# Two-modality cross attention on eight cores: the loads of the x and context rows move from SyncE's DMA queue to ScalarE's

## The chip, the cores and the metric

The kernel runs on the eight cores of one Trainium2 chip. Each core has its own engines: TensorE (PE, matrix products, with its weight loads as PEld), VectorE (DVE), ScalarE (ACT), GpSimd (POOL) and SyncE (SP), and 16 DMA engines that move data between HBM and the on-chip memory. A DMA is issued by an instruction on SyncE's or ScalarE's instruction stream, which puts it on that engine's DMA queue; the transfer itself then runs beside the engines. The batch of 16 is split into two batches per core, and every core holds its own copy of the weights. The metric is the device time of the slowest core in microseconds (us), as the median over runs.

## The reference

x has shape (16, 256, 512), the two contexts have shape (16, 256, 256). Each context attends from x with its own weights; the outputs are added to x, and a normalised linear layer with a residual follows.

```python
def _cma(x1, x2, ln1_g, ln1_b, ln2_g, ln2_b, Wq, bq, Wk, bk, Wv, bv, Wo, bo):
    e = Wq.shape[1]
    scale = e ** (-0.5)
    x1n = _ln(x1, ln1_g, ln1_b)
    x2n = _ln(x2, ln2_g, ln2_b)
    q = x1n @ Wq + bq
    k = x2n @ Wk + bk
    v = x2n @ Wv + bv
    attn = jax.nn.softmax(jnp.einsum('bqe,bke->bqk', q, k) * scale, axis=-1)
    ctx = jnp.einsum('bqk,bke->bqe', attn, v)
    return ctx @ Wo + bo
out_a = _cma(text, audio, ...)
out_v = _cma(text, video, ...)
output = out_a + out_v + text
residual = output
output = _ln(output, ln_g, ln_b) @ fc_W + fc_b
return output + residual
```

## The kernel before

Everything is in 32-bit floats. The kernel never forms q and k: for each modality m (0 is audio, 1 is video) it multiplies the query and key weights into one matrix M first, and the value and output weights into WA. Weights come packed: `qk0` and `qk1` are the key and query weights side by side, 512 rows of 770 floats, loaded in four quarters of 128 rows each (`qk[m][:, e, :]`, here called qk00 to qk03 and qk10 to qk13, 3,080 bytes per row). x is loaded by batch (x0, x1), 128 rows of 4,096 bytes each; a context (ctx0, ctx1) as 128 times two rows of 2,048 bytes. The small vectors (gains and shifts of the normalisations, `vec`) are 128 rows of 128 bytes.

The order on each engine is the order in which its block of the program is written; engines wait for each other through semaphores, and a DMA raises its semaphore when all of it has landed. SyncE's block (L215) issues, in this order, qk00, x0, qk01 to qk03, x1, qk10, qk11, ctx0, qk12, qk13, ctx1, then the biases, `vo` (value and output weights) and `fcW`, and later the stores. ScalarE's block (L521) issues the one DMA of `vec` and then works.

The front of the program on the other engines:

- TensorE (L464 and on): `warm_up`, eleven products of a tile of ones; `joined_weights(0, 0)` and `(0, 1)`, eight products that need qk00 and qk01; `turn_z1(0)`, eight transposes of x0's normalised rows; `joined_weights(0, 2)` and `(0, 3)`, which need qk02 and qk03; `project_batch(0, 0)` and `(1, 0)`, and so on with qk10 and the second batch.
- VectorE (L866 and on): two constants; `scaled_gains` (L863), which waits for `vec` and makes `g1s`; `x_moments(0)` (L723, L726), which waits for x0; `norm_x(0)` (L731), which waits for GpSimd's reciprocal root; then the low parts of z1T and M. `ctx_moments` (L737) comes much later.
- ScalarE: `bias_product(0, 0)` and `(0, 1)` (into `u_prod`), which need qk00 and qk01, then the high parts of z1T, `bias_product(0, 2)`, the high parts of M. Its first activation is preceded by a table load (ACT_TABLE_LOAD).

In the trace `z` stands for the tiles z1, z2 and y, and `in_ctx_dram` and `in_fside_BxSxS_dram` are the two contexts.

Of the kernel before, what the change touches and what calls it, by code (L numbers as in the profile page):

```python
# [32 lines left out]
def build(nc, a):  # L33

    B, S, D = a["x"].shape
# [3 lines left out]
    T = S // P  # L39
# [11 lines left out]
    x_rows = a["x"].rearrange("b (p t) d -> b p (t d)", t=T)  # L51
    out_rows = a["out"].rearrange("b (p t) d -> b p (t d)", t=T)
    ctx_rows = [a[n].rearrange("b (p t) d -> p b (t d)", t=T) for n in ("ctx_512", "fside_BxSxS_0")]

    def par(m, name):
        return a[f"L0_xattn_{MODS[m]}_{name}"]

    ctx = ExitStack()
    with ctx:
        def sb(name, shape, dt=F32, stack=ctx):  # L60
            return stack.enter_context(nc.sbuf_tensor(name, shape, dt))

        def sem(name):
            return ctx.enter_context(nc.semaphore(name))
# [29 lines left out]
        x_in = sb("x_in", [P, TILES, D])  # L94
        z2 = sb("z2", [P, 2, TILES, D2])
# [63 lines left out]
        x_loaded = [sem(f"x{b}_loaded") for b in range(B)]  # L159
        ctx_loaded = [sem(f"ctx{m}_loaded") for m in (0, 1)]  # L160
# [45 lines left out]
        def columns(n):  # L206

            if n < TILES - 1:
                return [(o_banks[n], slice(0, D))]
            return [(o_banks[n], slice(0, D // 2)), (y_banks[n], slice(D // 2, D))]  # L210
# [4 lines left out]
        @block.sync  # L215
        def _(sp):
            def load_qk(m, e):
                sp.dma_start(qk[m][:, e, :], a[f"qk{m}"][e * P:(e + 1) * P, :]).then_inc(qk_loaded[m][e], 16)

            def load_x(b):  # L220
                sp.dma_start(x_in[:, b * T:(b + 1) * T, :].rearrange("p t d -> p (t d)"),
                             x_rows[b]).then_inc(x_loaded[b], 16)

            def load_ctx(m):
                sp.dma_start(z2[:, m].rearrange("p (b t) d -> p b (t d)", b=B), ctx_rows[m]).then_inc(ctx_loaded[m], 16)

            def load_vo(m, h):
                half = slice(h * EC // 2, (h + 1) * EC // 2)
                sp.dma_start(vo[m][:, half, :],
                             a[f"vo{m}"].rearrange("(c p) n -> p c n", p=P)[:, half, :]).then_inc(vo_loaded[m][h], 16)  # L230

            def load_biases():

                sp.wait_ge(zeroed, 5)
                for m in (0, 1):
                    sp.dma_start(c_row[m:m + 1, :], par(m, "bo")[None, :]).then_inc(rows_loaded, 16)
                sp.dma_start(f_row[0:1, :], a["L0_xattn_fc_b"][None, :]).then_inc(rows_loaded, 16)

            def load_fc():
                sp.dma_start(fcW[:], a["L0_xattn_fc_W"].rearrange("(c p) n -> p c n", p=P)).then_inc(fc_loaded, 16)  # L240

            def store(n):
                b, t = divmod(n, T)
                for i, (_, cols) in enumerate(columns(n)):
                    sp.wait_ge(out_ready, n + i + 1)
                    sp.dma_start(out_rows[b, :, t * D + cols.start:t * D + cols.stop], y[:, n, cols]).then_inc(stored, 16)


            load_qk(0, 0)
            load_x(0)  # L250
            load_qk(0, 1)
            load_qk(0, 2)
            load_qk(0, 3)
            load_x(1)
            load_qk(1, 0)
            load_qk(1, 1)
            load_ctx(0)
            load_qk(1, 2)
            load_qk(1, 3)
            load_ctx(1)  # L260
            load_biases()
            load_vo(0, 0)
            load_vo(0, 1)
            load_vo(1, 0)
            load_vo(1, 1)
            load_fc()
            for n in range(4):
                store(n)
            sp.wait_ge(stored, 16 * (TILES + 1))
# [250 lines left out]

        @block.scalar  # L521
        def _(act):
            def load_vectors():
                act.dma_start(vec[:, 0:NVEC], a["vectors"]).then_inc(vec_loaded, 16)

            def copy(out, in_, **kw):
                return nc.scalar.activation(out, in_, ACT.Identity if "bias" in kw else ACT.Copy, **kw)  # L527

            def bias_product(m, e):

                act.wait_ge(qk_loaded[m][e], 16)
                if m:
                    act.wait_ge(u_sums, 2)
                copy(u_prod[:, DC + e, :], qk[m][:, e, 0:D2 + 1], scale=qk[m][:, e, BQ:BQ + 1]).then_inc(bias_products, 1)
# [86 lines left out]
                copy(yT_hi[:, n, :], y_banks[n][:]).then_inc(yt_hi, 1)  # L621


            load_vectors()
            bias_product(0, 0)
            bias_product(0, 1)
            for k in range(DC):
# [441 lines left out]
```

## Time and profile before

| | |
|---|---|
| time, median of three runs | 100.23 us (100.1 to 113.94) |
| profiled execution | 100.22 us |
| its span, slowest core | 98.3 us (core 5; the others 97.5 to 98.1) |
| TensorE busy | 92.5 us, 94% |
| VectorE busy | 59.3 us, 60% |
| ScalarE busy | 41.6 us, 42% |
| GpSimd busy | 29.8 us, 30% |
| SyncE's DMA queue (q1) | 4326 packets, 10.51 MB |
| ScalarE's DMA queue (q10) | 144 packets, 0.02 MB |

Busy time says how long an engine had an instruction in flight, as a share of the span. A landing is the time from the issue of a DMA to the end of its last part. The chain of waits follows the work that ended last back to its beginning, at each step to what released it. In the time line a row stands for a run of equal instructions (x8 for eight), with start and duration in us, and in brackets the idle time of the engine before it and what ended that. The trace has the executions of all eight cores; the page shows core 5, the slowest.

### The profile page before, as it was taken

How to read it: one execution, taken by the hardware profiler on the slowest of the kernel's cores; microseconds unless marked ns; L12 is line 12 of the kernel's file. 1: busy time of each engine (PE TensorE's matmuls, PEld its weight loads, DVE VectorE, ACT ScalarE, POOL GpSimd, SP SyncE). 2: the span in 40 equal slices, each digit the busy share in tenths (PEclk: the TensorE clock that was granted, in tenths of full speed). 3: DMA queues.
4: the chain of work that ended last, by engine and by line, in shares of the span. 5: the costliest groups of instructions: out<-in, count | busy, mean ns of one | idle time of the engine just before them, and what ended most of it. 6: DMA issues, size and time to landing. Idle time of an engine off the chain costs nothing.

```text
span 98.3 us, 1350 instructions; the slowest of 8 cores (97.5 to 98.3 us)
## 1 busy us (share of the span) xinstructions
PE 92.5 (94%) x452; PEld 73.0 (74%) x452; DVE 59.3 (60%) x128; ACT 41.6 (42%) x92; POOL 29.8 (30%) x44
## 2 busy tenths in 40 slices
PE   5993999998999999999999999999999999999990
PEld 5983688987978888765684646488878888788880
DVE  1006458595685899954329999996326656553331
ACT  5112259407088850047972996144532040642000
POOL 6001100496229192000000000001384993498000
DMA  0989989999999500000000000000000000011332
GB/s 16 299 210 324 283 262 306 331 380 299 301 348 298 208 1 0 0 7 0 0 0 0 0 0 0 0 0 0 7 0 0 0 0 0 0 54 56 113 122 92
DMA packets 4477, 10.62 MB, mean 108 GB/s; under 512 B 499, under 2 KB 755, under 8 KB 4470
## 3 DMA queue, kind: packets, MB, share of 16 engines
q1 hardware_dynamic: 4326, 10.51, 33.7%
q8 instruction: 4, 0.07, 0.3%
q10 hardware_dynamic: 144, 0.02, 0.1%
q14 instruction: 3, 0.02, 0.1%
HBM read 9.48 MB, written 1.05 MB: 107 GB/s over the span
## 4 chain that ended last, share of the span: by engine, by line
PE 79%; DVE 8%; DMA 7%; POOL 2%; issue 1%; ACT 0%; SPq 0%; POOLq 0%
PE prod L275 37%; PE turn L275 35%; DMA x_in<-in_x_dram 7%; DVE z1T L701 1%; DVE z L745 1%; DVE ctx_bn L737 1%; DVE x_bn L723 1%; PE turn L305 1%; PE turn L358 1%; POOL ctx_rstd L975 1%; DVE z L731 1%; PE prod L358 1%; PE prod L443 1%; PE prod L404 1%; PE turn L404 1%; PE turn L443 1%
## 5 line engine op out<-in xcount | busy, mean ns | idle before, releaser
L275 PE MATMUL prod<-qk 128*128 128x258 f32 x64 | 15.1, 384 | 1.5 <-DMA qk<-in_qk_dram 1.5
L275 PEld LDWEIGHTS prod<-qk 128*128 128x128 f32 x64 | 11.7, 190 | 3.3 <-DMA qk<-in_qk_dram 1.9
L275 PE MATMUL turn<-z1T,M 128*128 128x256 f32 (+1 forms) x72 | 12.3, 326 | 0.4 <-DVE z1T L701 0.4
L275 PEld LDWEIGHTS turn<-z1T,M 128*128 128x128 f32 x72 | 10.5, 188 | 1.8 <-issue 0.6
L954 POOL TENSOR_TENSOR row_parts<-c_row,row_parts 128x512 fp32r<-128x512 f32 x1 | 1.3, 1268 | 30.9 <-ACT row_parts L527 30.9
L957 POOL TENSOR_TENSOR u_prod<-u_prod 128x514 f32<-128x514 f32 x6 | 7.1, 1190 | 4.4 <-ACT u_prod L527 4.1
L275 PE MATMUL turn<-vo 128*128 128x512 f32 x16 | 7.3, 597 | 0.0
L527 ACT ACTIVATE z1T<-turn 128x256 fp32r<-128x256 f32 (+1 forms) x10 | 3.6, 433 | 8.4 <-PE turn L305 6.8
L275 PE MATMUL prod<-vo 128*128 128x512 f32 x16 | 7.2, 592 | 0.0
L527 ACT ACTIVATE u_prod<-qk 128x257 f32<-128x257 f32 x8 | 3.9, 522 | 6.0 <-DMA qk<-in_qk_dram 6.0
L275 PE MATMUL turn<-fc,M 128*128 128x512 f32 x24 | 6.1, 403 | 0.0
L795 DVE SCALAR_TENSOR_TENSOR c_row<-vo,c_row 128x512 f32<-128x512 f32 x8 | 6.0, 750 | 0.1
L275 PE MATMUL prod<-WA,z1T 128*128 128x512 f32 x24 | 6.0, 400 | 0.0
L701 DVE TENSOR_TENSOR z1T<-turn,z1T 128x256 fp32r<-128x256 f32 (+1 forms) x10 | 4.2, 472 | 3.0 <-ACT z1T L527 3.0
L275 PE MATMUL prod<-fc,M 128*128 128x256 f32 (+1 forms) x36 | 6.0, 320 | 0.0
L275 PE MATMUL turn<-WA,z1T 128*128 128x512 f32 x24 | 5.9, 395 | 0.0
L1008 POOL TENSOR_TENSOR x_in<-x_in,c_row 128x512 f32<-128x512 f32 x4 | 5.1, 1292 | 2.2 <-ACT c_row L527 2.2
L275 PE MATMUL turn<-ones 128*128 128x128 f32 x22 | 4.7, 404 | 1.1 <-DVE ones L856 1.1
L1013 POOL TENSOR_TENSOR z<-z,f_row 128x512 f32<-128x512 f32 x4 | 5.1, 1297 | 1.9 <-ACT f_row L527 1.9
L275 PEld LDWEIGHTS prod<-fc,M 128*128 128x128 f32 x36 | 5.1, 188 | 0.5
L275 PEld LDWEIGHTS turn<-WA,z1T 128*128 128x128 f32 x24 | 4.5, 188 | 1.1
L275 PEld LDWEIGHTS turn<-ones 128*128 128x128 f32 x22 | 4.5, 314 | 1.1 <-DVE ones L856 1.1
(119 smaller groups left out, 168.0 us busy)
## 6 DMA issues: line engine op xcount, KB each, us to landing
qk<-in_qk_dram SPq DMA_DIRECT2D x8, 385.0 KB, 10.5
vo<-in_vo_dram SPq DMA_DIRECT2D x4, 770.0 KB, 16.4
x_in<-in_x_dram SPq DMA_DIRECT2D x2, 512.0 KB, 8.5
fcW<-in_L_xattn_fc_W_dram SPq DMA_DIRECT2D x1, 1024.0 KB, 17.4
out_dram<-z SPq DMA_DIRECT2D x3, 256.0 KB, 2.1
z<-in_ctx_dram SPq DMA_DIRECT2D x1, 512.0 KB, 13.3
z<-in_fside_BxSxS_dram SPq DMA_DIRECT2D x1, 512.0 KB, 14.7
out_dram<-z SPq DMA_DIRECT2D x2, 128.0 KB, 1.7
```

The source lines that it names most:

```text
L275: return nc.tensor.matmul(out, l, r, start=start, stop=stop)
L305: last = nc.tensor.transpose(z1T_banks[k][:, n * P:(n + 1) * P], z1[:, n, k * P:(k + 1) * P], ident[:])
L358: last = nc.tensor.transpose(z2T_banks[k][:, n * P:(n + 1) * P], z2[:, m, n, j * P:(j + 1) * P], ident[:])
L404: last = nc.tensor.transpose(s_banks[k][:, kt * S + t * P:kt * S + (t + 1) * P], probs[:, k, t, kt * P:(kt + 1) * P], ident[:])
L443: last = nc.tensor.transpose(y_banks[n][:, c * P:(c + 1) * P], yn[:, n, c * P:(c + 1) * P], ident[:])
L527: return nc.scalar.activation(out, in_, ACT.Identity if "bias" in kw else ACT.Copy, **kw)
L701: return nc.vector.tensor_tensor(out, in_, h.bitcast(F32), ALU.subtract)
L795: nc.vector.scalar_tensor_tensor(c_row[:], vo[m][:, e, KW:], vo[m][:, e, BV:BV + 1], c_row[:], ALU.mult, ALU.add).then_inc(c_parts, 1)
L954: return nc.gpsimd.tensor_tensor(out, in_, h.bitcast(F32), ALU.subtract)
L957: return nc.gpsimd.tensor_tensor(out, a, b, ALU.add)
L1008: nc.gpsimd.tensor_tensor(x_in[:, n, :], x_in[:, n, :], c_row[:], ALU.add).then_inc(res_ready, 1)
L1013: nc.gpsimd.tensor_tensor(y[:, n, :], y[:, n, :], f_row[:], ALU.add).then_inc(yf_ready, 1)
```

## The change

The functions `load_x` and `load_ctx` move from SyncE's block to ScalarE's, and their calls with them. On ScalarE the order is x0, `vec`, x1, ctx0, ctx1. What is loaded, into which tile, and who waits for it stay as they were.

```diff
@@ SyncE's block
             load_qk(0, 0)
-            load_x(0)
             load_qk(0, 1)
             load_qk(0, 2)
             load_qk(0, 3)
-            load_x(1)
             load_qk(1, 0)
             load_qk(1, 1)
-            load_ctx(0)
             load_qk(1, 2)
             load_qk(1, 3)
-            load_ctx(1)
             load_biases()
@@ ScalarE's block
+            def load_x(b):
+                act.dma_start(x_in[:, b * T:(b + 1) * T, :].rearrange("p t d -> p (t d)"),
+                             x_rows[b]).then_inc(x_loaded[b], 16)
+
+            def load_ctx(m):
+                act.dma_start(z2[:, m].rearrange("p (b t) d -> p b (t d)", b=B), ctx_rows[m]).then_inc(ctx_loaded[m], 16)
+
...
+            load_x(0)
             load_vectors()
+            load_x(1)
+            load_ctx(0)
+            load_ctx(1)
             bias_product(0, 0)
             bias_product(0, 1)
```

SyncE's first instructions before the change; `qk` is a quarter of the packed weights, `x_in` a batch of x, and `z` with `in_ctx` or `in_fside` a context.

```order
L218 DMA qk<-in_qk_dram 128x770
L221 DMA x_in<-in_x_dram 128x1024
L218 DMA qk<-in_qk_dram 128x770 x3
L221 DMA x_in<-in_x_dram 128x1024
L218 DMA qk<-in_qk_dram 128x770 x2
L225 DMA z<-in_ctx_dram 128x2x512
L218 DMA qk<-in_qk_dram 128x770 x2
L225 DMA z<-in_fside_BxSxS_dram 128x2x512
```

SyncE's queue with the change, from its first load to the last one before the stores.

```order
L218 DMA qk<-in_qk_dram 128x770 x8
L229 DMA c_row<-in_L_xattn_a_bo_dram 1x512
L229 DMA c_row<-in_L_xattn_v_bo_dram 1x512
L230 DMA f_row<-in_L_xattn_fc_b_dram 1x512
L222 DMA vo<-in_vo_dram 128x2x770 x4
L233 DMA fcW<-in_L_xattn_fc_W_dram 128x4x512
```

The eight quarters of `qk` now follow one another, with no batch of x and no context between them.

ScalarE's first instructions before the change; `vec` is the load of the small vectors.

```order
L524 DMA vec<-in_vectors_dram 128x32
L527 ACT_TABLE_LOAD
L527 ACTIVATE u_prod<-qk 128x257 x2
L527 ACTIVATE z1T<-turn 128x256 x4
L527 ACTIVATE u_prod<-qk 128x257
```

The same place with the change.

```order
L513 DMA x_in<-in_x_dram 128x1024
L520 DMA vec<-in_vectors_dram 128x32
L513 DMA x_in<-in_x_dram 128x1024
L517 DMA z<-in_ctx_dram 128x2x512
L517 DMA z<-in_fside_BxSxS_dram 128x2x512
L523 ACT_TABLE_LOAD
L523 ACTIVATE u_prod<-qk 128x257 x2
L523 ACTIVATE z1T<-turn 128x256 x4
```

The load of `vec` is now second on ScalarE's queue, behind x0, and the table load stands behind all five issues. VectorE's order is the same in both kernels: `g1s<-vec` stands ahead of the moments of x0.

## Rows read from the trace of the kernel before

**Rows 1.** Spans of the cores: span and mean granted TensorE clock.

```profile
core 2: 98.1 us, clock 1.000
core 5: 98.3 us, clock 1.000
```

**Rows 2.** Chain of waits, core 5: start us, us, what.

```profile
1.18 6.44 DMA x_in<-in_x_dram
...
7.65 1.29 DVE x_bn L723 x2
...
11.39 0.98 PE turn L305 x7
12.38 3.48 PE prod L275 x16
```

**Rows 3.** Time line, core 5: start us, us, engine, line, instruction [idle before <-releaser].

```profile
0.73 0.40 ACTq L524 DMA_DIRECT2D vec<-in_vectors_dram  x1
...
0.74 0.38 SPq L218 DMA_DIRECT2D qk<-in_qk_dram  x1
...
1.17 1.28 ACT L527 ACT_TABLE_LOAD   x1 [1.17 <-PEq L1047]
...
3.23 0.45 SPq L221 DMA_DIRECT2D x_in<-in_x_dram  x1
3.71 1.28 SPq L218 DMA_DIRECT2D qk<-in_qk_dram  x2
...
4.85 0.17 DVE L863 TENSOR_SCALAR g1s<-vec 128x8 f32<-128x8 f32 x1 [3.59 <-DMA vec<-in_vectors_dram]
5.03 0.76 SPq L225 DMA_DIRECT2D z<-in_ctx_dram  x1
...
5.56 1.91 PE L275 MATMUL prod<-qk 128*128 128x258 f32 x8
...
8.95 2.01 PE L275 MATMUL prod<-qk 128*128 128x258 f32 x8 [1.48 <-DMA qk<-in_qk_dram]
...
10.34 1.00 DVE L731 TENSOR_SCALAR z<-x_in,x_mv,x_rstd 128x512 f32<-128x512 f32 x2 [1.19 <-POOL x_rstd L975]
```

**Rows 4.** DMA issues, core 5: qk00, vec, x1, qk10; KB, us to landing.

```profile
qk<-in_qk_dram SPq DMA_DIRECT2D x1, 385.0 KB, 3.9
vec<-in_vectors_dram ACTq DMA_DIRECT2D x1, 16.0 KB, 4.1
...
x_in<-in_x_dram SPq DMA_DIRECT2D x1, 512.0 KB, 10.6
...
qk<-in_qk_dram SPq DMA_DIRECT2D x1, 385.0 KB, 11.5
```

**Rows 5.** Windows, core 5: busy by engine, PEclk, DMA share, GB/s.

```profile
3.00:4.00 1.00, 1.00 (x7) 1.00 (x7) 0.00 (x0) 0.00 (x0) 0.00 (x0) 1.00 0.98 359
4.00:6.00 2.00, 2.00 (x13) 1.95 (x13) 0.17 (x1) 0.51 (x1) 0.00 (x0) 1.00 1.08 183
14.00:16.00 2.00, 2.00 (x12) 1.64 (x10) 0.90 (x3) 1.41 (x4) 0.00 (x0) 1.00 0.99 313
```

**Rows 6.** DMA issues, core 3, issued before 0.9 us: qk00 and vec.

```profile
qk<-in_qk_dram SPq DMA_DIRECT2D x1, 385.0 KB, 3.0
vec<-in_vectors_dram ACTq DMA_DIRECT2D x1, 16.0 KB, 3.2
```

**Rows 7.** Time line, core 2, from x0's moments to its transposes.

```profile
6.80 1.29 DVE L723 BATCH_NORM_STATS2 x_bn<-x_in 128x6 f32<-128x512 f32 x2 [1.55 <-DMA x_in<-in_x_dram]
...
9.16 2.01 PE L275 MATMUL prod<-qk 128*128 128x258 f32 x8 [1.24 <-DMA qk<-in_qk_dram]
9.49 1.00 DVE L731 TENSOR_SCALAR z<-x_in,x_mv,x_rstd 128x512 f32<-128x512 f32 x2 [1.18 <-POOL x_rstd L975]
...
11.00 1.04 PE L305 MATMUL turn<-ident,z 128*128 128x128 f32 x8
```

**Rows 8.** Time line, core 3, TensorE's second product.

```profile
9.03 2.01 PE L275 MATMUL prod<-qk 128*128 128x258 f32 x8 [2.04 <-DMA qk<-in_qk_dram]
```

## Blind prediction

> **What bounds the kernel now.** I read the cores' spans first: the profiled core 5 takes 98.3 us and core 2, which I need below, 98.1 [rows 1]. The profiled execution took 100.22 us, so 1.9 us lie around the span of its slowest core; the median of the three runs is 100.23, practically the same, and a sum made against the profiled execution needs no correction.
>
> Next the chain of waits: it starts in the load of x's first batch (x0 below), which lands at 7.62, goes through VectorE's moments and normalisation and comes to TensorE with the transposes at 11.39. The next product follows at 12.38, right where the transposes end, and the chain goes on from there on TensorE [rows 2]. So the front of the program sets the end: what delays the transposes of x0 delays everything, and later loads have room (the contexts are first touched long after all of them have landed).
>
> Third, the time line of that front [rows 3]. TensorE multiplies the first weight quarter (qk00) at 5.56, takes 1.91 us, and then waits 1.48 us for the second (qk01), which lands at 8.95. VectorE works in order: before x0's moments it must make `g1s`, which waits for the vectors' load (vec). That costs nothing now: vec is alone on ScalarE's queue and `g1s` is done at 5.02, while x0 lands at 7.62 [rows 2, 3].
>
> Fourth, the landings [rows 4]. SyncE's transfers land in the order of issue. In MB moved since the start, vec included (0.394 for a quarter of qk, 0.524 for x0, x1 or a context, 0.016 for vec, from the shapes): 0.41 at 4.64 (qk00), 0.93 at 7.62 (x0), 1.33 at 8.95 (qk01), 2.64 at 13.83 (x1), 3.04 at 15.2 (qk10). After that I go on at 313 GB/s [rows 5]. I take this curve as given for the changed kernel too, since the same bytes go through the same engines. What changes is which bytes come when.
>
> **How two queues share.** There is one sample in the trace: vec on ScalarE's queue beside qk00 on SyncE's, issued at 0.73 and 0.74 [rows 3]. A transfer of 16 KB landed 0.2 us behind one of 385 KB: 4.1 us after issue against 3.9. On core 3, where qk00 came early, it was 3.2 against 3.0 [rows 4, 6]. The small transfer thus goes at the pace of the large one on the other queue. Both have 128 rows, so turn and turn about by row fits: eight short rows per engine finish with eight long ones. That is the value I take. The bounds are that vec lands right behind x0, or that one queue goes wholly first (rivals).
>
> **The change, part by part.**
>
> *Issues.* ScalarE gets four more, at most 0.76 us each by the dearest of the moved kind seen, the context's [rows 3]. Five issues from 0.73 end by 4.5, and the table load behind them, 1.28 us [rows 3], is over by 5.8, before ScalarE's first input, qk00, at 7.6. That landing is the cover; without it about 3 us of ScalarE would show. SyncE loses four issues; its transfers already queue for over 10 us after issue [rows 4], so issuing earlier gains nothing. Biases, `vo` and `fcW` follow the same sum of bytes: nothing.
>
> *qk00 and x0 run side by side.* Row by row both finish at 0.93 MB. For x0 that is the same 7.62. For qk00 it is 7.6 instead of 4.64. TensorE therefore starts its first product at 7.6 instead of 5.56, ends at 9.5, takes qk01 at once (1.33 MB, 8.95 as now), and ends at 11.5 instead of 10.96. By itself this costs about half a microsecond or less, because 1.48 us of waiting disappears.
>
> *vec goes behind x0 on the same queue.* This is the term that decides. vec's rows now alternate with qk01's, so it lands 0.2 us behind qk01, at 9.15 on core 5. `g1s` (0.17 us, and some 0.05 of hand-over) follows, and only then may x0's moments start: 9.37 instead of 7.65. From the start of the moments to the end of the normalisation it is 10.34 + 1.00 - 7.65 = 3.69 us [rows 2, 3], so 13.06. The last seven transposes take 0.98 [rows 2] and end at 14.04 instead of 12.37: **+1.7 us**, 100.0 on core 5. On core 2, qk01 lands at 9.16 and x0 was there by 6.80, so: 9.16 + 0.2 + 0.22 = 9.58, plus 9.49 + 1.00 - 6.80 = 3.69, plus 0.98, makes 14.25 against 12.04 now: **+2.2**, 100.3 [rows 1, 7].
>
> *The third and fourth quarters.* qk02 shares with x1 (done at 2.25 MB), qk03 with half a context, whose rows are half as long: 2.25 + 0.394 + 0.262 = 2.91 MB, about 14.8. Core 5's TensorE asks for it at 14.04 + 1.8 = 15.8: 1.0 us of cover. Should vec come early, qk03 is late next. qk10, at 3.56 MB or 16.9, is wanted after 20: free. x1 and the contexts come earlier, and nobody waits for them.
>
> *Sum.* The slowest core goes to 100.2, between the 100.0 and 100.3 worked out, against 98.3. The shift is 1.9 us and the time 100.22 + 1.9 = **102.1 us**. Nothing later gives it back, as the chain is TensorE's own from there, and VectorE's and ScalarE's shares in it follow TensorE.
>
> **Rivals.**
>
> *Whole shares in turn.* If an engine takes one queue's whole share of a transfer and then the other's, ScalarE's first, the order is x0, qk00, vec, qk01, x1, qk02, a whole context, qk03. vec then no longer gates, but qk03 lands at 3.17 MB, 15.6, so its product ends at 17.4 instead of 15.86: +1.6, 101.8. Against it: vec, though issued first, landed behind qk00 on both cores shown [rows 4, 6]. With SyncE's first, vec stands behind qk01 and the forecast holds. By the Trainium skill, "DMA: Bandwidth & Descriptors", section "Queues, rings and completion order", each engine drains a whole packet from one ring, typically some 9 to 17 descriptors, before it switches; an eight-row share with its completion would be one such packet, and this sentence is where the rival comes from. The 0.2 us do not tell the two apart. 15%.
>
> *The weights are pushed back.* ScalarE's queue is favoured throughout: all 2.1 MB of it go ahead, qk03 lands at 3.69 MB, 15.2 + 0.65/0.313 = 17.3, and its product ends at 19.1: +3.3, 103.5. It decides once ScalarE's queue has moved over 1.65 MB by 15.8. For it: x rows are longer than qk rows. Against: vec got no precedence. 10%.
>
> *Not slower.* Between 4 and 6 us the engines are busy but move 183 GB/s, against 359 the microsecond before [rows 5]. If a second queue fills that stretch, 0.35 MB more move and every landing comes 1.1 us earlier. With vec still beside qk01 that leaves +0.6, some 100.9 (10%). If moreover vec lands right behind x0, the moments start at 6.9, 0.75 us earlier than now, and the time is 99.5 (8%). The point is x0's moments starting before 7.65, for which vec must land by 7.4. Against it: the share of the DMA engines is near 1 already in that stretch, and one queue alone reaches 313 later. The same page of the Trainium skill, section "Issuing engines are not separate DMA queues", says that issuing from several engines saves only the sequencer's time to issue, as all run on the same engines and interleave; by that the bandwidth stays, the stretch is not filled, and the trace's busy share agrees.
>
> *The clock.* TensorE will stand idle from the end of its warm-up to 7.6, some 2 us. If that brings its lower level back, 1.2 instead of 2.4 GHz, the first two products take twice the 1.91 and 2.01 us of now [rows 3], 3.8 and 4.0 us, end near 15.4 and delay the transposes by 2.4 us more: 104.5. Against it: on core 3 TensorE idled 2.04 us and still ran the next eight in 2.01, as core 5 did after 1.48 [rows 3, 8]. 7%.
>
> **How the numbers follow.** The forecast has 50%, from 101.5 to 102.8: the shifts of cores 5 and 2 give 101.9 and 102.4, and 0.4 lie on either side, as the landings of one transfer differ by more than that between cores. Two per cent, about what a measurement of this kernel tells from no change, puts the upper line at 102.23, inside the forecast's own spread: I count 22 of its 50 points above it. With 3 of the 15 of whole shares, the 10 of pushed-back weights and the 7 of the clock, slower by over 2% has 0.42. Faster by over 2%, below 98.2, would take more than the best case worked out: 0.03. Within 2% keeps 0.55. The range 100.6 to 103.6 holds the forecast, whole shares, most of the half-filled stretch and half of the pushed-back weights, together about 80%; the gain and the clock lie outside.
>
> **What would show it.** Right: the chain of waits begins with vec instead of x0; `g1s` starts near 9.1 instead of 4.85, x0's moments right behind it; TensorE's first product starts near 7.6 with no wait before the second, and from the transposes on every piece lies some 1.9 us later. Wrong: vec landing well ahead of qk01, TensorE waiting for qk03 (whole shares or pushed-back weights), the first eight products taking nearer 3.8 than 1.9 us (the clock), or more than 300 GB/s between 4 and 6 us (the filled stretch).

## Result and profile after

The changed kernel takes 103.33 us, median of four runs (102.98 to 117.5), against 100.22 for the kernel before on the same chip (100.1 to 113.94). The ratio is 1.0303, 95% interval 1.0249 to 1.0357. Executions in which one die runs at a lower clock and over 1% longer than the other are left out of every ratio; the 117.5 and the 113.94 are such, and so are all of e7 below. By the ratio the change makes the kernel slower by 3.0 us. The forecast was 102.1 with a range of 100.6 to 103.6, half of the chances on 101.5 to 102.8. The time lies near the upper end of the range and outside that band, and the loss is over half as large again as the 1.9 us worked out.

The spans of some cores; core 4, the slowest, is the one of the page (the counterpart of [rows 1]).

```profile
core 0: 99.0 us, clock 1.000
...
core 4: 101.8 us, clock 0.983
core 5: 100.9 us, clock 1.000
core 6: 101.3 us, clock 0.983
```

Before, all cores had 97.5 to 98.3 us at a clock of 1.000. Now they lie between 99.0 and 101.8, and two of them, 4 and 6, lost clock. The page shows where on core 4: PEclk in 40 slices of 2.54 us, with the share of the DMA engines and GB/s.

```profile
PEclk9999957999999999999999999999999999999999
DMA  1989999999997300000000000000000000002232
GB/s 24 248 252 273 291 324 347 328 320 280 334 316 264 134 3 0 6 0 0 0 0 0 0 0 0 0 0 0 0 6 0 0 0 0 0 8 98 109 111 95
```

Nothing but the sixth and seventh slice, 12.7 to 17.8 us, is below 9 in the first row. The DMA engines are as busy as before, and the loads are done in the fourteenth slice. The early windows of core 4, in the columns of [rows 5]:

```profile
3.00:4.00 1.00, 1.00 (x7) 1.00 (x7) 0.00 (x0) 0.00 (x0) 0.00 (x0) 1.00 0.93 241
4.00:6.00 2.00, 2.00 (x10) 1.82 (x9) 0.00 (x0) 1.28 (x1) 0.00 (x0) 1.00 1.07 237
```

The thin stretch of [rows 5] is gone, but the microsecond ahead of it lost as much: from 3 to 6 us core 4 has 238 GB/s on average, (241 + 2 x 237) / 3, where core 5 had 242 before. Not every core is like that. From 2 to 8 us each core had 241 to 257 GB/s before; now one core of each neighbouring pair has more, 271 to 282 (cores 0, 3, 5 and 7), and the other less, 234 to 242 (cores 1, 2, 4 and 6). The two of a pair together have 0 to 5% more than before. So the second queue brought little bandwidth, and none to the slower core of a pair.

The two queues on the page: q1 is SyncE's, q10 ScalarE's; packets, MB and share of the 16 engines' time.

```profile
q1 hardware_dynamic: 3494, 8.41, 25.6%
q10 hardware_dynamic: 976, 2.11, 7.3%
```

The chain of waits of core 4, in order of time (the counterpart of [rows 2]): start us, us, what.

```profile
1.19 8.14 DMA vec<-in_vectors_dram
...
9.36 0.17 DVE g1s L863
9.53 1.19 DVE x_bn L723 x2
...
13.18 1.75 PE turn L294 x7
14.93 4.35 PE prod L264 x16
19.28 3.12 PE turn L264 x24
```

The chain now begins in the load of the small vectors, 16 KB, which takes 8.14 us from issue to landing. Then come `g1s` and the moments of x0, as the forecast put it; the chains of the other seven cores begin with vec too. x0 itself was there 2 us earlier, as its landing below says. Behind that the rows show something the forecast did not have in its sum: seven transposes take 1.75 us instead of 0.98, and the sixteen products of qk02 and qk03 4.35 instead of 3.48.

The landings on core 4, in the order qk00, x0, qk01, vec, qk02, x1, qk10, ctx0 (the counterpart of [rows 4]; KB, and us from issue to landing). With the issues, the landings are 6.8, 7.3, 8.9, 9.3, 12.4, 13.1, 17.8 and 18.0.

```profile
qk<-in_qk_dram SPq DMA_DIRECT2D x1, 385.0 KB, 6.1
x_in<-in_x_dram ACTq DMA_DIRECT2D x1, 512.0 KB, 6.6
...
qk<-in_qk_dram SPq DMA_DIRECT2D x1, 385.0 KB, 7.7
vec<-in_vectors_dram ACTq DMA_DIRECT2D x1, 16.0 KB, 8.1
...
qk<-in_qk_dram SPq DMA_DIRECT2D x1, 385.0 KB, 10.7
x_in<-in_x_dram ACTq DMA_DIRECT2D x1, 512.0 KB, 11.4
...
qk<-in_qk_dram SPq DMA_DIRECT2D x1, 385.0 KB, 14.6
z<-in_ctx_dram ACTq DMA_DIRECT2D x1, 512.0 KB, 15.8
```

They come in pairs, one of each queue: qk00 with x0, qk01 with vec, qk02 with x1. The context has twice as many rows as a quarter, and it ends with qk10, the second of the two quarters, qk03 and qk10, that went by beside it. That fits the turn by row on which the forecast rested. The packets of the two queues show it more directly: core 4 has 37 on q1 and 31 on q10 from 3 to 4 us, 39 and 39 from 4 to 5. That is some two per engine and queue, where whole shares of eight rows in turn would show one queue alone. The forecast had 7.6 for the first pair, 8.95 and 9.15 for the second, 2.25 MB for the third, which is 12.4 between the points of its curve, and 16.9 for qk10.

The clock, from the time line and the windows of core 4 (columns as in [rows 3] and [rows 5]):

```profile
6.84 4.10 PE L264 MATMUL prod<-qk 128*128 128x258 f32 x16 [0.73 <-DMA qk<-in_qk_dram]
...
12.81 2.12 PE L294 MATMUL turn<-ident,z 128*128 128x128 f32 x8 [1.87 <-DVE z L731]
...
14.72 4.56 PE L264 MATMUL prod<-qk 128*128 128x258 f32 x16
```

```profile
12.00:14.00 2.00, 1.12 (x5) 0.97 (x6) 1.00 (x2) 0.32 (x1) 0.08 (x1) 0.79 0.98 311
14.00:16.00 2.00, 2.00 (x8) 1.73 (x7) 1.70 (x4) 1.62 (x5) 0.00 (x0) 0.50 0.99 322
```

TensorE idled 0.73 us, worked 4.1, idled 1.87, and the granted clock fell from 1.00 to 0.50, the lower of its two levels, while it ran the transposes. That cost 0.77 us on the seven transposes of the chain and 0.87 on the products. So core 4 would have ended near 100.2 without it (101.8 less the two, an estimate), where the forecast put the slowest core. On core 6 the clock fell earlier, 0.50 from 8.0 to 11.4 us, in the first sixteen products; they took 5.48 us and ended at 12.8, before the normalised rows of x0 were there, so that the wait for vec covered it. Core 6 shows the other half of the surplus: it got vec only after 10.4.

```profile
10.43 0.17 DVE L863 TENSOR_SCALAR g1s<-vec 128x8 f32<-128x8 f32 x1 [9.17 <-DMA vec<-in_vectors_dram]
```

`g1s` starts between 8.22 and 10.43 on the eight cores, where the forecast had 9.2 and 9.4 on the two it worked out.

### The profile page after: what moved, and what is told of

Read it like the earlier page. It is cut to its first block, busy times and chain, and to the rows that moved or that the text cites. A ratio compares the mean times of both kernels' runs of the same rounds, so it can differ in the third digit from the quotient of the medians.

```text
span 101.8 us, 1350 instructions; the slowest of 8 cores (99.0 to 101.8 us)
## 1 busy us (share of the span) xinstructions
PE 94.8 (93%) x452; PEld 74.7 (73%) x452; DVE 59.5 (58%) x128; ACT 41.8 (41%) x92; POOL 29.9 (29%) x44
## 3 DMA queue, kind: packets, MB, share of 16 engines
q1 hardware_dynamic: 3494, 8.41, 25.6%
## 4 chain that ended last, share of the span: by engine, by line
PE 78%; DMA 8%; DVE 7%; POOL 2%; issue 1%; ACTq 0%; ACT 0%; POOLq 0%
PE prod L264 37%; PE turn L264 34%; DMA vec<-in_vectors_dram 8%; PE turn L294 2%; DVE z1T L701 1%; DVE z L745 1%; DVE ctx_bn L737 1%; DVE x_bn L723 1%; PE turn L347 1%; POOL ctx_rstd L975 1%; DVE z L731 1%; PE prod L432 1%; PE turn L432 1%; PE turn L393 1%; PE prod L393 1%; PE prod L347 1%
## 5 line engine op out<-in xcount | busy, mean ns | idle before, releaser
L264 PE MATMUL prod<-qk 128*128 128x258 f32 x64 | 16.1, 402 | 0.8 <-DMA qk<-in_qk_dram 0.7
L264 PEld LDWEIGHTS prod<-qk 128*128 128x128 f32 x64 | 12.4, 202 | 3.2 <-DMA qk<-in_qk_dram 1.5
L704 DVE SCALAR_TENSOR_TENSOR M<-prod,g1s,M 128x258 fp32r<-128x258 f32 x8 | 3.5, 482 | 3.7 <-ACT M L523 3.7
```

Source lines behind the costliest of these rows:

```text
L264: return nc.tensor.matmul(out, l, r, start=start, stop=stop)
L704: return nc.vector.scalar_tensor_tensor(out, in_, s, h.bitcast(F32), op, ALU.subtract)
```

## Experiments

The theories at the start were three. The wait for vec makes the loss. The late quarters qk02 and qk03, which take turns with x1 and the contexts, make it. Or the fall of the clock makes it. The first four runs take one of them away or put it in alone; the later ones follow up what was left. Ratios are to the kernel before, in brackets the 95% interval.

**e1, vec ahead of x0 on ScalarE's queue.**

```diff
-            load_x(0)
             load_vectors()
+            load_x(0)
             load_x(1)
```

> The changed kernel with vec issued ahead of x0 on ScalarE's queue. Theory (the two queues are served turn and turn about by row): vec's eight rows per engine alternate with qk00's, so both are there near 4.7 us, but x0's rows then alternate with qk01's and x0 lands at 1.33 MB, near 8.9, instead of 6.0 to 7.3. x0's moments start near 9.0 instead of 9.4: the time falls by 0.4 us at most, 102.7 to 103.3. Rival (x0 lands as before and only vec's place matters): x0 lands near 7.5, the moments start there, and the time is 101.0 or less.

Measured: 1.0361 [1.0323, 1.0400], 103.92 us. Landings on core 4, of vec, x0 and qk01:

```profile
vec<-in_vectors_dram ACTq DMA_DIRECT2D x1, 16.0 KB, 3.7
x_in<-in_x_dram ACTq DMA_DIRECT2D x1, 512.0 KB, 8.5
qk<-in_qk_dram SPq DMA_DIRECT2D x1, 385.0 KB, 7.8
```

x0, issued 0.4 us later than in the changed kernel, lands at 9.7 instead of 7.3: it lost its place beside qk00 to vec's 16 KB and now stands beside qk01, which landed at 9.0. So here a transfer's place among the other queue's transfers went by the rows ahead of it, not by the bytes. That part came as expected; the time did not, it is 0.6 us over what I wrote, and its interval overlaps that of the changed kernel. On four of the cores the clock fell again, and the products of qk02 and qk03 took up to 5.33 us instead of 3.65, here on core 0:

```profile
14.05 5.33 PE L264 MATMUL prod<-qk 128*128 128x258 f32 x16
```

I had not put that into the expectation, though the idle time ahead of the transposes stayed.

**e2, `scaled_gains` behind `norm_x(0)`, both queues as changed.** Nobody waits for vec ahead of x0's moments.

```diff
-            scaled_gains()
             x_moments(0)
             norm_x(0)
+            scaled_gains()
```

> The changed kernel with VectorE's scaled_gains moved behind norm_x(0); both queues as in the changed kernel. Theory (the wait for vec in front of x0's moments is the loss): the moments start when x0 lands, 6.0 to 7.4, the transposes move 2 us forward, and then the fourth quarter qk03, landing near 15.2, holds TensorE by up to 1 us: 101.0 to 101.8, the clock at 1.000 or nearly. Rival (the loss is the sharing of the queues as such, vec only the last of several late landings): qk02 and qk03 hold TensorE as long, 102.7 to 103.3.

Measured: 1.0233 [1.0188, 1.0278], 102.64 us: between the two ranges, near the rival's. All clocks read 1.000. The moments do start with x0, between 6.0 and 8.0. TensorE then waits for the weights, on core 4 for qk02 and on core 6 for qk03, and on core 2, the slowest, the chain of waits begins with qk03:

```profile
14.14 2.01 PE L264 MATMUL prod<-qk 128*128 128x258 f32 x8 [0.86 <-DMA qk<-in_qk_dram]
```

```profile
16.14 2.01 PE L264 MATMUL prod<-qk 128*128 128x258 f32 x8 [1.97 <-DMA qk<-in_qk_dram]
```

So the wait for vec is not the whole loss. It lies over a second one of nearly the same size, and taking it away gives back 0.7 of 3.0 us; the two intervals overlap a little, so that the 0.7 is not shown beyond them. The forecast had named it ("should vec come early, qk03 is late next") but had priced it by core 5 alone, with qk03 at 14.8 there and 15.2 in the expectation. On the slow cores of this run it landed at 16.1 to 16.5.

**e3, one queue, vec behind qk01.** The kernel before, with vec's load moved from ScalarE to SyncE.

```diff
@@ SyncE's block
             load_x(0)
             load_qk(0, 1)
+            load_vectors()
             load_qk(0, 2)
@@ ScalarE's block
-            load_vectors()
             bias_product(0, 0)
```

> The kernel before, with vec taken from ScalarE's queue and issued on SyncE's behind qk01; there is no second queue any more. Theory (the wait for vec makes the loss, whichever queue it is on): vec lands 0.1 to 0.3 us behind qk01, near 9.1, x0's moments start near 9.3, 1.7 to 2.2 us late; 102.0, and up to 103.0 if TensorE's clock falls in the idle time ahead of the transposes on some core, as in the changed kernel. Rival (two queues are needed for the loss): at most 100.8.

Measured: 1.0296 [1.0252, 1.0341], 103.21 us. The late vec, without any second queue, costs as much as the whole change. That is 0.2 us more than I had allowed even with the clock in it. `g1s` starts between 8.57 and 9.82, and on two cores the clock falls; core 4 is the slowest, at 101.7:

```profile
9.13 0.17 DVE L863 TENSOR_SCALAR g1s<-vec 128x8 f32<-128x8 f32 x1 [7.87 <-DMA vec<-in_vectors_dram]
...
13.77 5.33 PE L279 MATMUL prod<-qk 128*128 128x258 f32 x16
```

**e4, six products of ones ahead of the transposes.** The changed kernel; the products overwrite a bank that the transposes fill anyway.

```diff
+            def filler(n):
+                for _ in range(n):
+                    mm(turn[0][:, 0:P], ones[:], ones[:], True, True)
...
             joined_weights(0, 1)
+            filler(6)
             turn_z1(0)
```

> The changed kernel with six products of the tile of ones, 1.6 us at the upper clock level, between joined_weights(0, 1) and turn_z1(0), where TensorE idled 1.1 to 2.0 us. Theory (the idle time ahead of the transposes brought the clock down on some cores, and that made the time 0.5 to 1.2 us longer than the wait for vec alone): all cores at 1.000, transposes in 1.0 to 1.1 us on every core, 102.0 to 102.8. Rival (the clock falls on cores that were not the slowest, or falls for another reason): clocks of 0.98 stay or the time stays within 0.3 us of 103.3.

Measured: 1.0380 [1.0296, 1.0464]. That is the rival's side. The clock no longer falls ahead of the transposes, on any core. It falls earlier, in front of the first product, where qk00 came late; on core 7 after 2.82 us of idling:

```profile
7.96 6.81 PE L264 MATMUL prod<-qk 128*128 128x258 f32 x16 [2.82 <-DMA qk<-in_qk_dram]
```

Those sixteen took 6.81 us, where 3.65 is the time of sixteen at the upper level; the fillers behind them came late too and held up the transposes, which start at 15.94 there. The experiment says that the filler was in one of two idle times, not that the clock is harmless.

**e5, only x0 and vec on ScalarE's queue, `scaled_gains` late.** x1 and the contexts stay between the weights.

```diff
@@ SyncE's block
             load_qk(0, 0)
-            load_x(0)
             load_qk(0, 1)
@@ ScalarE's block
+            load_x(0)
             load_vectors()
@@ VectorE's block
-            scaled_gains()
             x_moments(0)
             norm_x(0)
+            scaled_gains()
```

> The kernel before with only x0 and vec on ScalarE's queue (x1 and the contexts stay between the weights on SyncE's) and scaled_gains behind norm_x(0). Theory (what is left of the loss once nobody waits for vec is that x1 and the contexts take turns with qk02 and qk03): qk02 lands near 10.4 and qk03 near 12.2 as in the kernel before, TensorE waits for neither, only qk00 is late; 100.3 to 101.0. Rival (a second queue in the first 8 us makes every early landing late by itself): 101.5 or more.

Measured: 1.0140 [1.0104, 1.0177], 101.7 us by the ratio: in the rival's range by its time, and yet, as the theory has it, no core waits for qk02 or qk03. Six cores are at 97.5 to 98.6, near the 97.5 to 98.3 of the kernel before. The slowest one lost clock, in front of its first product:

```profile
core 2: 98.6 us, clock 1.000
...
core 4: 100.0 us, clock 0.983
```

```profile
7.60 5.43 PE L274 MATMUL prod<-qk 128*128 128x258 f32 x16 [1.94 <-DMA qk<-in_qk_dram]
```

Against e2, taking x1 and the contexts back to SyncE's queue gives 0.9 us, although e5 lost clock on its slowest core; their turns with the weights are worth at least about that once nobody waits for vec.

**e6, the changed kernel with fillers in both idle times.**

```diff
             warm_up()
+            filler(6)
             joined_weights(0, 0)
             joined_weights(0, 1)
+            filler(6)
             turn_z1(0)
```

> The changed kernel with six products of the tile of ones behind the warm-up and six more ahead of turn_z1(0), so that TensorE is idle for little in front of either. Theory (idle time brings the clock down; one filler only moved the fall to the first idle time): all cores at 1.000, joined_weights(0, 2) and (0, 3) in 3.65 us on every core, and the time is that of the wait for vec alone, 102.2 to 103.0. Rival (the fall has another cause): some cores at 0.98, 103.0 to 104.0.

Measured: 1.0273 [1.0237, 1.0308], 103.05 us by the ratio. All clocks are at 0.995 or above, and all cores run the products of qk02 and qk03 in 3.65 us. Yet the time lies just above the first range, among the rival's numbers. Core 6, the slowest, has vec at 10.75:

```profile
core 6: 101.5 us, clock 0.999
```

```profile
10.75 0.17 DVE L869 TENSOR_SCALAR g1s<-vec 128x8 f32<-128x8 f32 x1 [9.48 <-DMA vec<-in_vectors_dram]
```

So the clock explains core 4 of the profiled execution, but without it the median hardly moves: other cores, with vec late, are as slow. The difference to the changed kernel, 0.3%, lies within the intervals.

**e7, weights first, as a version that might beat both.** One queue, qk01 ahead of x0, and the third product ahead of the transposes.

```diff
@@ SyncE's block
             load_qk(0, 0)
-            load_x(0)
             load_qk(0, 1)
+            load_x(0)
             load_qk(0, 2)
@@ TensorE's block
             joined_weights(0, 1)
+            joined_weights(0, 2)
             turn_z1(0)
-            joined_weights(0, 2)
             joined_weights(0, 3)
```

> The kernel before with qk01 issued ahead of x0 on SyncE's queue and joined_weights(0, 2) ahead of turn_z1(0) on TensorE; one queue, vec as in the kernel before. Theory (the order of the landings sets the front): qk01 lands near 7 and TensorE loses its wait of 1.48 us for it, x0 lands near 8.9, its normalised rows are there at 12.6, when joined_weights(0, 2) has just ended; the fourth product ends at 15.4 instead of 15.86: 99.7 to 100.0. Rival (x0's landing gates whatever is put in between): the transposes run 1.3 us later and the time is 100.8 or more.

Measured: no ratio. In the profiled execution the four cores of die 0, at full clock, have 97.7 to 98.5 us, no better than before. The time line of core 0 shows why there is little to gain:

```profile
8.92 1.29 DVE L723 BATCH_NORM_STATS2 x_bn<-x_in 128x6 f32<-128x512 f32 x2 [4.00 <-DMA x_in<-in_x_dram]
...
10.71 2.01 PE L275 MATMUL prod<-qk 128*128 128x258 f32 x8 [1.28 <-DMA qk<-in_qk_dram]
```

TensorE loses its wait for qk01 and waits 1.28 us for qk02 instead. Whether the kernel is faster stays open; I see no sign of it, and no version with a ratio beats the kernel before.

**e8, e3 with the filler ahead of the transposes.** One queue, vec behind qk01, and no idle time that brings the clock down.

```diff
             joined_weights(0, 1)
+            filler(6)
             turn_z1(0)
```

> The run e3 (one queue, vec behind qk01) with six products of the tile of ones ahead of turn_z1(0), so that the idle time there no longer brings the clock down. Theory (with one queue the wait for vec costs what was forecast, 1.7 to 2.2 us; the rest in e3 was the clock, and in the changed kernel it is the wider spread of the landings over the cores with two queues): all cores at 1.000, g1s starts between 8.5 and 9.6 on every core, 102.0 to 102.5. Rival (the wait costs as much with one queue as with two): 102.9 or more, as in e6.

Measured: 1.0192 [1.0138, 1.0245], 102.15 us, as expected. `g1s` starts between 8.41 and 9.57; core 0 is the latest:

```profile
core 0: 100.4 us, clock 1.000
```

```profile
9.57 0.17 DVE L868 TENSOR_SCALAR g1s<-vec 128x8 f32<-128x8 f32 x1 [8.30 <-DMA vec<-in_vectors_dram]
...
14.20 3.65 PE L279 MATMUL prod<-qk 128*128 128x258 f32 x16
```

This is the forecast's term by itself: 1.9 us for vec landing with qk01. Against e3, whose interval just fails to meet this one, the clock was worth about 1 us there.

**e9, e5 with the filler behind the warm-up.**

```diff
             warm_up()
+            filler(6)
             joined_weights(0, 0)
```

> The run e5 (only x0 and vec on ScalarE's queue, scaled_gains late) with six products of the tile of ones behind the warm-up, so that TensorE does not idle while qk00 is on its way. Theory (what is left in e5 is the clock on one or two cores): all cores at 1.000 and 100.2 to 101.0. Rival (qk00 landing late costs the time itself): 101.4 or more, with the clock at 1.000.

Measured: 1.0061 [1.0034, 1.0088], 101.0 us by the ratio: the upper end of the first range. All clocks are at 1.000. Against e5, whose interval does not meet this one, the clock was worth 0.8 us there. What is left, 0.6 us, is late landings on the slow cores. On core 0, with 99.2 the slowest, the chain of waits begins with qk01, landed at 10.14; on core 6 qk00 and x0 are late:

```profile
core 6: 99.1 us, clock 1.000
```

```profile
8.15 3.75 PE L274 MATMUL prod<-qk 128*128 128x258 f32 x16 [0.76 <-DMA qk<-in_qk_dram]
8.30 1.29 DVE L732 BATCH_NORM_STATS2 x_bn<-x_in 128x6 f32<-128x512 f32 x2 [7.04 <-DMA x_in<-in_x_dram]
```

## Why the prediction was right, and where not

*How the queues share* held: the landings of core 4 come in the forecast's pairs. With whole shares in turn one of qk00 and x0 would have had the engines to itself and landed near 4.7 or 5.3, by the curve; they landed at 6.8 and 7.3. In e1 the pair is qk01 and x0, at 9.0 and 9.7, where whole shares with SyncE's first would put qk01 at 0.80 MB, near 7. The packet counts of the two queues speak against whole shares too. By the Trainium skill ("DMA: Bandwidth & Descriptors", section "Queues, rings and completion order") an engine drains a whole packet, typically some 9 to 17 descriptors, before it switches; the runs show no turn as long as a transfer's share of eight rows, and row by row fits.

*Issues cost nothing* held, though the price of one was too low: on core 4 a context's issue on ScalarE took up to 1.03 us, not 0.76 at most. The five together ended within the 4.5 us allowed, the table load began at 4.18, and ScalarE still waited 1.35 us for qk00 behind it.

*qk00 and x0 run side by side* held: 6.8 and 7.3 on core 4, 7.6 forecast. TensorE's first product starts at 6.8 to 7.3 on cores 1, 2, 4 and 6, but at 5.5 to 6.3 on the other four, the faster ones of their pairs.

*vec behind x0 decides* held in place and mechanism: the chain starts with it, and e3 and e8 make the loss with nothing but a late vec. Its size was right by itself, 1.9 us in e8, and too small with two queues, 2.7 in e6, where the clock is full too. The step that failed is the curve of landings ("I take this curve as given for the changed kernel too"). Over eight cores `g1s` starts from 8.41 to 9.57 with one queue (e8; in e3 from 8.57 to 9.82), but from 8.22 to 10.43 in the changed kernel and 8.32 to 10.75 in e6. On core 4 qk10 came at 17.8 where the curve has 16.9, on core 6 `g1s` starts more than 1 us later than on either forecast core, and the slowest core counts. The uneven shares of neighbouring cores would make such a spread, but not by themselves: core 5, one of the faster from 2 to 8 us, has `g1s` at 10.00. The intervals of e8 and e6 overlap a little, so the time alone does not settle this last difference of 0.8 us either; the spread of `g1s` goes with it in both runs. What sets the spread stays open.

*The third and fourth quarters* were given 1.0 us of cover. In the changed kernel nothing waits for them, so the sum was not touched. But behind the wait for vec they are the next gate, and a larger one than I said: e2 costs 2.3 us, of which 0.9 or more come from the turns of x1 and the contexts (e5).

*The clock* I put at 7%, at the first idle time, and I let one row of core 3, 2.04 us of idling without loss [rows 8], speak against it. There it did fall, on core 6, and the wait for vec covered it. The second idle time, ahead of the transposes, was in the forecast's own numbers (11.5 to 12.6) and I never looked at it for the clock. It took 1.6 us from core 4 of the profiled execution. In the median it makes little, 0.3% between the changed kernel and e6, and that is not shown beyond the intervals.

*Not slower* did not come. Between 4 and 6 us two cores passed the 300 GB/s that I had named as its sign, core 1 with 302 and core 5 with 311, and it did not help them: vec still landed behind qk01, and their `g1s` start at 9.80 and 10.00. The sum of that rival took core 5's shift alone; with the 1.9 us of the forecast its 100.9 would be 101.0. By the Trainium skill ("DMA: Bandwidth & Descriptors", section "Issuing engines are not separate DMA queues") DMAs issued from several engines run on the same DMA engines and interleave, and issuing from several only saves the time to issue. Core 4 agrees, with 238 GB/s from 3 to 6 us against 242 on core 5 before; the pairs of cores, with 0 to 5% more from 2 to 8 us, have a little more than that.

That leaves the chances: I put slower by over 2% at 0.42 and within 2% at 0.55. With the spread over the cores and the clock in the sum, the former had to be the likelier. And that the range holds the time is partly luck: it reached to 103.6 for the sake of weights pushed back behind ScalarE's queue, which did not happen; the band worked out for the mechanism itself ended at 102.8.

## What to carry to other kernels

Two queues that share the DMA engines took turns row by row here: a small load placed behind a big one on its queue arrived with what the other queue sent then, however few bytes it had. Before a load is moved, look who waits for it in order: here 16 KB that one engine needs ahead of everything were worth 1.9 us, and behind that wait stood a second one of nearly the same size. Price the slowest core, not the profiled one, and look at every new idle time of TensorE for its clock.

## What the runs showed of the hardware

TensorE's granted clock fell to its lower level after idle times of 1.87 us (core 4 of the changed kernel), 1.94 (core 4 of e5) and 2.82 (core 7 of e4), but not after 2.04 in the kernel before [rows 8], 2.19 (core 5 of the changed kernel) or 2.45 (core 3 of e1, ahead of the transposes). So the length of one idle time does not tell whether it falls; what does stays open here. A fall made the work behind it 1.6 to 3.2 us longer on that core. With six short products in the idle time (e6, e8, e9) it fell on no core of the profiled executions.

The mean clock of a core does not show every slow stretch. On core 2 of the changed kernel it is 1.000, and yet the first sixteen products took 5.32 us instead of 3.65, single ones up to 797 ns where 381 is usual; core 1 of e2 has 5.21 us in the same place. On both a later wait covered it, for vec on the one and for qk03 on the other.

Neighbouring cores part company when both queues start with a large transfer. From 2 to 8 us the two of a pair differ by 17 to 53 GB/s in the changed kernel and in e2, e4, e5, e6 and e9, and by 11 at most in the kernel before, in e3 and e8 with one queue for all early loads, and in e1, where ScalarE's queue starts with vec. In e6 the first quarter reached ScalarE at 8.04 on core 6 and at 5.16 on core 7:

```profile
8.04 0.51 ACT L529 ACTIVATE u_prod<-qk 128x257 f32<-128x257 f32 x1 [2.47 <-DMA qk<-in_qk_dram]
```

```profile
5.16 0.51 ACT L529 ACTIVATE u_prod<-qk 128x257 f32<-128x257 f32 x1 [0.38 <-DMA qk<-in_qk_dram]
```

Cores 2 and 3 (5.43 and 7.88) and cores 4 and 5 (5.25 and 7.39) do the same. Which of a pair is early changes from run to run. That they compete for something shared would fit, but no run here tests it.
